# A graph layer and an expert layer on one core: the item bias added on VectorE, another order of the loads, and a second relu on ScalarE

## The chip, the cores and the metric

The kernel runs on one core of one Trainium2 chip. The metric is the device time of one execution in microseconds (us). The core has five engines that run their own queues and meet through semaphores: TensorE (PE; its weight loads are listed as PEld), VectorE (DVE), ScalarE (ACT), GpSimd (POOL) and SyncE (SP), which here issues nearly all transfers (rows named SPq). A transfer counts as landed when its semaphore has risen by 16.

## The reference, cut to what matters

```python
def gnn(user, item_feat, adj, W_item, b_item, W_user, b_user):
    h = item_feat @ W_item.T + b_item              # 10000 x 128
    b = user @ W_user.T + b_user
    return relu(adj @ h + b)                       # adj: 10000 x 10000, f32

x = x + gnn(layernorm(x), ...)
# expert layer on t = layernorm(x): 8 experts, one per token
probs = softmax(t @ gate_w + gate_b)
idx, prb = argmax(probs), max(probs)
# tokens of an expert in order of arrival; at most C = 1563 are kept
hmid = relu(buf @ w1 + b1)                         # 128 -> 512
y = (hmid @ w2 + b2)[idx, pos] * prb * kept        # 512 -> 128
x = x + nan_to_num(y)
```

## The kernel before

**Stage 1, the stream.** The 10000 tokens are worked in 20 blocks of 500 (`u` = 0 to 19). For each block the 10000 x 500 part of the adjacency, transposed on the host, is streamed in 39 chunks of two 128-row tiles (`c` = 0 to 38; 128 x 1000 f32, 512 KB) and a rest of 16 rows. ScalarE rounds a chunk (`split_high`, `a_hi`, L469), VectorE takes the remainder (`split_low`, `a_lo`, L662), and TensorE makes three products for each tile: rounded by rounded h, remainder by rounded h, rounded by remainder of h (L998 to L1000). There are eight buffers for raw chunks (`RAW`), five for the split ones (`SPLIT`): ScalarE may be five chunks ahead of TensorE, SyncE eight chunks ahead of VectorE.

**h is made during block 0.** The items come in 21 units: unit 0 has two tiles of 128 items, units 1 to 19 have four, unit 20 is the rest of 16 (`load_item`, `make_h`, `h_high`, `h_low`). For a unit TensorE first puts the bias into PSUM by a small bf16 matmul of ones with three rows that add up to the bias (L978, the rows made by `bias_parts` on VectorE at the start), then adds the f32 matmuls of the item tiles (L982). ScalarE rounds the unit straight from PSUM (`h_hi`, L462), VectorE subtracts (`h_lo`, L652). Unit 0 and 1 are made ahead of the first product; before the products of each odd chunk `c` comes unit (c + 3) / 2. At most three item units are loaded ahead (`IT`), and two PSUM banks take turns.

**Per block** there are also the statistics and the normalisation of the tokens for the user part (`stats_1`, `std_1`, `norm_1`, `turn_xn1`, `copy_xn1t`, `user_part`), and for the block before: relu, the sum with x, its transposition together with the gate's logits (`turn_x1`), `softmax`, `choose`, `count_rows`, `count`, `place`, `address` and `slots_of`, which give each token its row in a DRAM buffer `slots`. POOL scatters the rows of a block there (`scatter`, L1152, four indirect transfers). Which chunk each step follows is written out by hand (`STEADY`, and `FINAL` for block 19). In block 19 the weights of experts 0 to 2 are loaded too (`load_w`), rounded and subtracted.

**The hand-over.** After the stream SyncE loads rows of experts 0 to 3 from `slots`: first the early groups (`nat_a`), before the last block's tokens are scattered; then, once `tail_i` is known, it writes filler rows behind the filled part of each expert's region (`fill_tail`, L377, two blocks each for experts 0 to 3 and four each for 4 to 7), and then loads the late groups (`nat_b`, L392). Each of these loads first reads its row address from a table in SBUF into a register (`value_load`, L391). The late loads wait for the page table, for the fillers and for the last scatter.

**Stage 2, the experts.** 33 units of 448 columns (23) or 224 (10), listed in `SEQ`. For unit `s`: `turn_x` transposes its rows, `x_high`/`x_low` split them, `up` makes four 128-row parts of the inner layer (12 matmuls), `relu_up` applies bias and relu (`hr`, L565), `split_h` on VectorE rounds parts 0 and 1 (`hh`, a copy, L903) and subtracts (`hl`, L905), `down` multiplies by w2, `y_out` adds the bias (L574), `turn_y` transposes back, `result` scales and adds x (L916), POOL writes the rows to the output by indirect transfers (`write`, L1171). TensorE's order is `up(s)`, `turn_y`, `down(s-1)`, `turn_x(s+2)`; ScalarE's is `relu_up(s)`, `y_out(s-1)`, `x_high(s+2)`; VectorE's is `split_h(s)`, `result`, `x_low(s+2)`.

## Time and profile before

| | us |
|---|---|
| median of 3 runs | 1367.71 (1364.62 to 1368.93) |
| the profiled execution, its time | 1366.93 |
| its span, first to last instruction | 1365.0 |
| its mean granted clock of TensorE | 0.995 |
| busy: PE, PEld, DVE, ACT, POOL | 1332.6, 1082.2, 1205.7, 1014.5, 251.0 |

Durations of the rows below are of this one execution. Starts are counted from the start of its span, which is 1.93 us shorter than its time. A matmul's end is modelled: neighbours overlap in the trace, and the pace of TensorE is read from the distance of their starts.

### The profile page before, as it was taken

To read this page: it belongs to the slowest core of one execution; us is meant where nothing else is said; L and a number is where in the kernel's file an instruction comes from. 1 tells how busy PE (TensorE), PEld (TensorE's weight loads), DVE (VectorE), ACT (ScalarE), POOL (GpSimd) and SP (SyncE) were. 2 spreads that over 40 slices of the span, in tenths; PEclk is the share of its full clock that TensorE was granted. 3 is DMA by queue.
4 is the path that set the end of the run, shared out by engine and by line. 5 is a ranking of instruction groups with operands and counts; after the bars stand their busy time and mean duration, and the time that the engine had idled before them with its cause. 6 is when DMAs were issued, how large, how long until landed. Compare 5 with 4: busy or idle time off the path is not lost. (4 is left out here: it accounts for less than half of the span.)

```text
span 1365.0 us, 19108 instructions
## 1 busy us (share of the span) xinstructions
PE 1332.6 (98%) x6153; PEld 1082.2 (79%) x6153; DVE 1205.7 (88%) x2167; ACT 1014.5 (74%) x1249; POOL 251.0 (18%) x198
## 2 busy tenths in 40 slices
PE   7999999999999999999999999999999998989996
PEld 5778878788888888878888888888887886878885
DVE  5779999999999999999999999999999999856563
ACT  4667788787887878878788787787877877746663
POOL 0000101101011010110101101011011012066776
PEclk9999999999999999999999999999999999989998
DMA  8899999999999999999999999999999999583551
GB/s 285 309 335 378 367 366 400 365 392 378 371 403 363 395 378 369 400 358 390 380 361 401 359 386 383 371 390 364 373 386 368 389 367 394 148 244 118 163 169 35
DMA packets 174529, 462.43 MB, mean 339 GB/s; under 512 B 27013, under 2 KB 65209, under 8 KB 174428
## 3 DMA queue, kind: packets, MB, share of 16 engines
q1 hardware_dynamic: 160604, 449.32, 88.8%
q0 software_dynamic: 13824, 11.88, 2.9%
q8 instruction: 49, 0.80, 0.2%
q14 instruction: 52, 0.43, 0.1%
HBM read 434.48 MB, written 31.52 MB: 341 GB/s over the span
## 5 line engine op out<-in xcount | busy, mean ns | idle before, releaser
L469 ACT ACTIVATE a_hi<-raw 128x1000 fp32r<-128x1000 f32 x780 | 795.8, 1037 | 203.8 <-PE acc L1000 107.1
L662 DVE TENSOR_TENSOR a_lo<-raw,a_hi 128x1000 fp32r<-128x1000 f32 x780 | 896.5, 1193 | 36.1 <-ACT a_hi L469 31.1
L998 PE MATMUL acc<-a_hi,h_hi 128*128 128x500 f32 x1560 | 627.4, 402 | 4.8 <-DVE a_lo L662 4.3
L999 PE MATMUL acc<-a_lo,h_hi 128*128 128x500 f32 x1560 | 610.4, 391 | 0.0
L1000 PE MATMUL acc<-a_hi,h_lo 128*128 128x500 f32 x1560 | 605.7, 388 | 0.0
L998 PEld LDWEIGHTS acc<-a_hi,h_hi 128*128 128x128 f32 x1560 | 294.2, 189 | 87.4 <-DVE a_lo L662 24.0
L1000 PEld LDWEIGHTS acc<-a_hi,h_lo 128*128 128x128 f32 x1560 | 293.8, 188 | 60.3
L999 PEld LDWEIGHTS acc<-a_lo,h_hi 128*128 128x128 f32 x1560 | 293.5, 188 | 57.2 <-issue 4.4
L1152 POOL DMA_INDIRECT slots<-pay,slot_i x80 | 134.0, 1675 | 967.4 <-DVE slot_i L788 892.8
L1171 POOL DMA_INDIRECT out<-nat_b x64 | 66.3, 1036 | 26.5 <-issue 14.6
L574 ACT ACTIVATE yt<-downs,wgt 128x448 f32<-128x448 f32 (+1 forms) x33 | 19.1, 578 | 62.7 <-PE downs L1108 51.0
L895 DVE TENSOR_TENSOR xl<-users,xh 128x448 fp32r<-128x448 f32 (+1 forms) x33 | 18.2, 551 | 51.4 <-ACT xh L556 51.4
L1171 POOL DMA_INDIRECT out<-nat_a x48 | 49.5, 1031 | 21.6 <-issue 13.1
L1108 PE MATMUL downs<-hr,w2r 128*128 128x448 f32 (+1 forms) x132 | 47.6, 482 | 0.0
L565 ACT ACTIVATE hr<-acc,wgt 128x448 f32<-128x448 f32 (+1 forms) x66 | 36.7, 583 | 0.4 <-PE acc L1089 0.4
L462 ACT ACTIVATE h_hi<-items 128x512 fp32r<-128x512 f32 (+2 forms) x21 | 12.0, 573 | 33.3 <-PE items L982 33.2
L565 ACT ACTIVATE hr<-items,wgt 128x448 f32<-128x448 f32 (+1 forms) x66 | 35.9, 578 | 1.2 <-PE items L1089 0.9
L905 DVE TENSOR_TENSOR hl<-hr,hh 128x896 fp32r<-128x896 f32 (+1 forms) x33 | 31.4, 951 | 1.1
L652 DVE TENSOR_TENSOR h_lo<-items,h_hi 128x512 fp32r<-128x512 f32 (+1 forms) x20 | 13.5, 677 | 20.6 <-ACT h_hi L462 20.6
L1108 PEld LDWEIGHTS downs<-hr,w2r 128*128 128x128 f32 x132 | 24.2, 189 | 9.3 <-issue 8.6
L903 DVE CAST hh<-hr 128x896 fp32r<-128x896 f32 (+1 forms) x33 | 19.4, 589 | 13.0 <-ACT hr L565 12.8
L509 ACT ACT_TABLE_LOAD x20 | 25.7, 1283 | 0.4
(135 smaller groups left out, 957.1 us busy)
## 6 DMA issues: line engine op xcount, KB each, us to landing
raw<-adj_main SPq DMA_DIRECT2D x780, 500.0 KB, 7.1
y_all<-yt SPq DMA_DIRECT2D x23, 224.0 KB, 2.0
xt<-x_t SPq DMA_DIRECT2D x20, 250.0 KB, 7.0
early<-item_t SPq DMA_DIRECT2D x19, 256.0 KB, 3.8
xin<-x_in SPq DMA_DIRECT2D x20, 224.0 KB
out<-pay SPq DMA_DIRECT2D x20, 224.0 KB
nat_a<-slots SPq DMA_DIRECT2D x16, 225.8 KB, 3.1
nat_b<-slots SPq DMA_DIRECT2D x16, 225.8 KB, 3.5
```

The costliest lines, as they stand in the source:

```text
L469: nc.scalar.activation(a_hi[n % SPLIT][:], raw[n % RAW][:], ACT.Copy).then_inc(hi_ready, 1)
L509: nc.scalar.activation(ex[:], logit[:], ACT.Exp).then_inc(exp_ready, 1)
L565: nc.scalar.activation(hr[s % HR][:, f, 0:n], ps_1[f][:, 0:n], ACT.Relu, bias=wgt[:, o:o + 1]).then_inc(relu_done, 1)
L662: nc.vector.tensor_tensor(a_lo[n % SPLIT][:], raw[n % RAW][:], a_hi[n % SPLIT][:].bitcast(f32), ALU.subtract).then_inc(lo_ready, 1)
L903: nc.vector.tensor_copy(hh[i][:, :, 0:n], hr[i][:, 0:NS, 0:n]).then_inc(hh_ready, 1)
L905: nc.vector.tensor_tensor(hl[i][:, :, 0:n], hr[i][:, 0:NS, 0:n], hh[i][:, :, 0:n].bitcast(f32), ALU.subtract).then_inc(hl_ready, 1)
L998: nc.tensor.matmul(acc[par], wh, hi, start=(t == 0), stop=False)
L999: nc.tensor.matmul(acc[par], wh, lo, start=False, stop=False)
L1000: last = nc.tensor.matmul(acc[par], wl, hi, start=False, stop=False)
L1108: last = nc.tensor.matmul(o, w2r[i][:, f, :], hr[b][:, f, 0:n], start=False, stop=(f == FC - 1))
L1152: nc.gpsimd.indirect_dma_start(slots, bass.IndirectOffsetOnAxis(ap=slot_i[v % 2][:, j:j + 1], axis=0), pay[v % 2][:, j, :], None, bounds_c ...
L1171: nc.gpsimd.indirect_dma_start(out, bass.IndirectOffsetOnAxis(ap=token, axis=0), row[:, 0:D], None, bounds_check=T - 1, oob_is_err=False). ...
```

## The change

1. *Bias.* The host writes the item bias into all 128 rows of the weights. `bias_parts` and the bias matmul go; `h_add` on VectorE adds the bias while it brings a unit from PSUM to one of two new tiles `h_sum`; `h_high` and `h_low` read `h_sum`. A PSUM bank is free again after `h_add`, not after `h_low`.
2. *Order of block 0.* Units are made one pair of chunks earlier, unit 2 before chunk 1 and unit 3 before chunk 2. ScalarE rounds chunk 0 before unit 0. The gate's column sum (`gate_sum`) and the constants made from it (`constants`) move from the start to chunks 8 and 9, `stats_1` of block 0 to chunk 12.
3. *Loads.* The weights are the first load, with a semaphore of their own; the constants follow with chunk 3, block 0's tokens with chunk 4. A first activation on a small tile (`warm`) stands ahead of ScalarE's wait for the weights. `load_w(0)` moves from chunk 4 of block 19 to chunk 16 of block 18.
4. *Block 19.* `norm_1` follows chunk 32 instead of 30, `turn_xn1` 31 instead of 29, `copy_xn1t` 35 instead of 32, `user_part` 36 instead of 34.
5. *Hand-over.* SyncE reads the eight addresses of the late rows of experts 0 and 1 before it waits for the fillers and the scatter, then issues the eight loads; the fillers of experts 4 to 7 follow after all the late loads. `turn_y(0)`, `result(0)` and POOL's `write(0)` come earlier, `write(0)` ahead of the last scatter.
6. *Experts.* ScalarE writes `hh` itself with a second relu out of PSUM for parts 0 and 1; VectorE's copy goes.

```diff
         def _(sp):
-            sp.dma_start(cst[:], const).then_inc(consts_in, 16)
-            sp.dma_start(wgt[:], weights).then_inc(consts_in, 16)
+            sp.dma_start(wgt[:], weights).then_inc(wgt_in, 16)
...
-                for p in PARTED:
-                    sp.dma_start(xin[par][p], x_v[u, p]).then_inc(x_full[par], 16)
                 for c in range(FULL):
-                    if first and c == 0:
-                        load_item(0)
-                        load_item(1)
-                    elif first and c % 2 == 1 and unit_of(c) + 1 < UNITS:
-                        load_item(unit_of(c) + 1)
+                    if c == (4 if first else 0):
+                        for p in PARTED:
+                            sp.dma_start(xin[par][p], x_v[u, p]).then_inc(x_full[par], 16)
+                    if first:
+                        if c == 3:
+                            sp.dma_start(cst[:], const).then_inc(consts_in, 16)
+                        if c <= 2:
+                            load_item(c)
+                        elif c % 2 == 1 and unit_of(c) + 1 < UNITS:
+                            load_item(unit_of(c) + 1)
...
-                            if c == (4, 22, 30)[e]:
+                            if e >= 1 and c == (22, 30)[e - 1]:
                                 load_w(e)
+                    if u == NB - 2 and c == 16:
+                        load_w(0)
...
             store_y(0)
-            store_y(1)
             wait_alone(sp, tail_ready, 1)
             for e in range(SOON):
                 fill_tail(e, tails_soon)
+            store_y(1)
+
+
+            sp.wait_ge(pages_ready, 1)
+            pages = [(e, g, b, page_of(e, b)) for e in range(2) for g in (2, 3) for b in range(GFIRST[g], GFIRST[g] + GROUPS[g], PAIR)]
             store_y(2)
+            sp.wait_ge(tails_soon, 16 * SOON)
+            sp.wait_ge(scattered[1], 16 * TJ * NB // 2)
+            for e, g, b, page in pages:
+                load_at(page, e, g, b, PAIR)
+            store_y(3)
+            load_pairs(2, (2, 3))
+            store_y(4)
+            load_pairs(3, (2, 3))
+            store_y(5)
             for e in range(SOON, E):
                 fill_tail(e, tails_set)
...
             def h_high(k):
-                act.wait_ge(h_made, k + 1)
+                act.wait_ge(h_added, k + 1)
...
-                    if first and unit_of(c + 1) > unit_of(c):
-                        h_high(unit_of(c + 1))
+                    if first and c <= 2:
+                        h_high(c)
+                    elif first and c % 2 == 0:
+                        h_high(c // 2 + 1)
...
-                    if c == (27 if u < NB - 1 else 32):
+                    if c == (27 if u < NB - 1 else 35):
                         copy_xn1t(u)
...
-            act.wait_ge(consts_in, 32)
             act.wait_ge(set_up, 1)
-            h_high(0)
+            nc.scalar.activation(warm[:], eps[:], ACT.Copy)
+            act.wait_ge(wgt_in, 16)
...
+                    if f < NS:
+                        nc.scalar.activation(hh[s % HR][:, f, 0:n], ps_1[f][:, 0:n], ACT.Relu,
+                                             bias=wgt[:, o:o + 1]).then_inc(hh_ready, 1)
...
+            def h_add(k):
+
+                dve.wait_ge(h_made, k + 1)
+                _, n = unit_tiles(k)
+                rows = P if k < UNITS else RS
+                bias = wgt[0:rows, BITEM:BITEM + D].unsqueeze(1).to_broadcast([rows, n, D])
+                nc.vector.tensor_tensor(h_sum[k % 2][0:rows, 0:n * D].rearrange("p (k d) -> p k d", d=D),
+                                        ps_h[k % 2][0:rows, 0:n * D].rearrange("p (k d) -> p k d", d=D), bias, ALU.add).then_inc(h_added, 1)
...
-            FINAL = dict(add_x1t=6, stats_2=13, norm_2=16, norm_1=30, gate=17, softmax=20, choose=20, count_rows=21,
+            FINAL = dict(add_x1t=6, stats_2=13, norm_2=16, norm_1=32, gate=17, softmax=20, choose=20, count_rows=21,
...
+                    if first and c <= 1:
+                        h_add(c + 1)
+                    elif first and c % 2 == 1 and (c + 3) // 2 <= UNITS:
+                        h_add((c + 3) // 2)
+                    if first and c == 9:
+                        constants()
...
             def split_h(s):
                 n, i = columns(s), s % HR
                 dve.wait_ge(relu_done, s * FC + NS)
+                dve.wait_ge(hh_ready, (s + 1) * NS)
...
-                nc.vector.tensor_copy(hh[i][:, :, 0:n], hr[i][:, 0:NS, 0:n]).then_inc(hh_ready, 1)
-                dve.wait_ge(hh_ready, s + 1)
...
             x_low(3)
+            result(0)
             softmax(v)
...
-                    if first and c % 2 == 1 and unit_of(c) + 1 <= UNITS:
-                        make_h(unit_of(c) + 1)
+                    if first and c in (1, 2):
+                        make_h(c + 1)
+                    elif first and c % 2 == 1 and (c + 5) // 2 <= UNITS:
+                        make_h((c + 5) // 2)
+                    if first and c == 8:
+                        gate_sum()
...
             up(2)
+            turn_y(0)
             down(1)
...
-            for s in range(S):
+            write(0)
+            scatter(NB - 1)
+            for s in range(1, S):
                 write(s)
```

## Rows read from the trace of the kernel before

**Rows 1.** Busy by stretch: length, then PE, PEld, DVE, ACT, POOL, PEclk, DMA, GB/s.

```profile
3.00:10.00 7.00, 1.32 (x5) 1.03 (x6) 3.38 (x16) 0.00 (x0) 0.00 (x0) 1.00 1.04 387
20.00:98.00 78.00, 78.00 (x393) 59.20 (x391) 58.00 (x70) 48.83 (x62) 1.07 (x2) 1.00 0.90 314
605.00:662.00 57.00, 57.00 (x256) 46.44 (x255) 54.68 (x96) 45.49 (x50) 7.56 (x5) 1.00 1.01 382
1112.00:1173.00 61.00, 57.44 (x255) 45.34 (x254) 56.67 (x108) 43.61 (x53) 11.25 (x7) 1.00 0.93 347
1209.60:1215.00 5.40, 5.34 (x24) 5.23 (x25) 2.45 (x7) 2.33 (x5) 3.21 (x4) 0.52 0.88 246
1215.00:1345.00 130.00, 130.00 (x694) 107.72 (x693) 77.17 (x166) 79.36 (x173) 90.87 (x87) 1.00 0.50 147
```

**Rows 2.** L1008 closes a block: its line (first, last start), and block 18's in the timeline.

```profile
L1008 PE MATMUL acc<-a_rest,h_hi x20: 384/387/394, 97.9 to 1173.2; 96*128 96x500 f32 x20
...
1111.73 0.38 PE L1008 MATMUL acc<-a_rest,h_hi 96*128 96x500 f32 x1
```

**Rows 3.** TensorE at the start: start, us, instruction [idle before, its releaser].

```profile
5.17 0.60 PE L1068 MATMUL users<-wgt,cst 128*128 128x8 f32 x2 [5.17 <-DMA wgt<-weights]
9.28 0.36 PE L978 MATMUL items<-b_rows,ones_b 3*128 3x256 bf16 x1 [3.51 <-DVE b_rows L634]
...
14.88 0.76 PE L998 MATMUL acc<-a_hi,h_hi 128*128 128x500 f32 x1 [1.55 <-DVE a_lo L662]
```

**Rows 4.** TensorE: the bias matmul's line from 20 to 98 us, and one unit.

```profile
L978 PE MATMUL items<-b_rows,ones_b x18: 252/385/385, 22.9 to 94.7; 3*128 3x512 bf16 x17, 3*96 3x128 bf16 x1
...
31.19 0.39 PE L978 MATMUL items<-b_rows,ones_b 3*128 3x512 bf16 x1
31.50 1.16 PE L982 MATMUL items<-wgt,early 128*128 128x128 f32 x8
32.42 0.48 PE L998 MATMUL acc<-a_hi,h_hi 128*128 128x500 f32 x1
```

**Rows 5.** Groups of block 0: count, busy us, mean ns, idle before.

```profile
L662 DVE TENSOR_TENSOR a_lo<-raw,a_hi 128x1000 fp32r<-128x1000 f32 x41 | 47.6, 1196 | 5.7 <-ACT a_hi L469 5.7
L469 ACT ACTIVATE a_hi<-raw 128x1000 fp32r<-128x1000 f32 x42 | 41.4, 1031 | 0.0
...
L652 DVE TENSOR_TENSOR h_lo<-items,h_hi 128x512 fp32r<-128x512 f32 x19 | 13.1, 690 | 17.0 <-ACT h_hi L462 17.0
```

**Rows 6.** Waits of TensorE in block 19: us in total, times, longest.

```profile
PE acc L998 <- DVE a_lo L662: 1.5, 3, 0.8
...
PE users L1018 <- DVE xn L689: 0.9, 1, 0.9
PE turned L1033 <- DVE rowsum L760: 0.9, 1, 0.9
```

**Rows 7.** The hand-over: TensorE's wait, SyncE's issues, the last scatter's line.

```profile
1209.66 0.64 PE L1045 MATMUL users<-cst,nat_b 112*128 112x112 f32 x2 [4.15 <-DMA nat_b<-slots]
...
1196.50 5.88 SPq L377 DMA_DIRECT2D slots<-early  x4
1204.10 8.93 SPq L392 DMA_DIRECT2D nat_b<-slots  x8
...
L1152 POOL DMA_INDIRECT slots<-pay,slot_i x4: 1188/1205/1417, 1192.0 to 1196.5; - x4
...
DMA to landing us min/median/max: 4.2/4.3/5.4
```

**Rows 8.** Relus: first unit's in the timeline; groups from 1215 to 1345 us.

```profile
1174.30 1.25 ACT L565 ACTIVATE hr<-items,wgt 128x448 f32<-128x448 f32 x2
...
L565 ACT ACTIVATE hr<-acc,wgt 128x448 f32<-128x448 f32 x38 | 23.7, 636 | 0.0
...
L903 DVE CAST hh<-hr 128x896 fp32r<-128x896 f32 x19 | 12.8, 675 | 9.4 <-ACT hr L565 9.4
```

**Rows 9.** POOL's last write that waited.

```profile
1339.27 0.94 POOL L1171 DMA_INDIRECT out<-nat_b  x1 [0.97 <-DVE nat_b L916]
```

More of the change, by code:

```diff
@@ L31 @@
 RS = 3 * STACK
-PARTS = 3
 HT = 4
@@ L135, in program @@
         ones_b = sb("ones_b", [P, P], bf16)
+        warm = sb("warm", [P, 1])
         tri_b = sb("tri_b", [P, P], bf16)
@@ L178, in program @@
             a_rest = sb("a_rest", [RS, U], f32r)
-            b_part = [sb(f"b_part{i}", [PARTS, D], bf16) for i in range(PARTS)]
-            b_left = [sb(f"b_left{i}", [PARTS, D]) for i in range(PARTS - 1)]
-            b_sum = [sb(f"b_sum{i}", [PARTS, D]) for i in range(PARTS - 1)]
-            b_rows = sb("b_rows", [PARTS, HT, D], bf16)
+            h_sum = [sb(f"h_sum{i}", [P, HT * D]) for i in range(2)]
             xin = [sb(f"xin{i}", [TP, TJ, D]) for i in range(2)]
@@ L458, in h_high @@
             def h_high(k):
-                act.wait_ge(h_made, k + 1)
+                act.wait_ge(h_added, k + 1)
                 at, n = unit_tiles(k)
                 rows = P if k < UNITS else RS
-                nc.scalar.activation(h_hi[0:rows, at * D:(at + n) * D], ps_h[k % 2][0:rows, 0:n * D], ACT.Copy).then_inc(hhi_ready, 1)
+                nc.scalar.activation(h_hi[0:rows, at * D:(at + n) * D], h_sum[k % 2][0:rows, 0:n * D], ACT.Copy).then_inc(hhi_ready, 1)
             def split_high(u, c):
@@ L651, in h_low @@
                     at, n = unit_tiles(k)
-                    nc.vector.tensor_tensor(h_lo[:, at * D:(at + n) * D], ps_h[k % 2][:, 0:n * D], h_hi[:, at * D:(at + n) * D].bitcast(f32),
+                    nc.vector.tensor_tensor(h_lo[:, at * D:(at + n) * D], h_sum[k % 2][:, 0:n * D], h_hi[:, at * D:(at + n) * D].bitcast(f32),
                                             ALU.subtract).then_inc(hlo_ready, 1)
@@ L655, in h_low @@
                     low = h_hi[2 * STACK:RS, KT * D:]
-                    nc.vector.tensor_tensor(low, ps_h[k % 2][2 * STACK:RS, 0:D], low.bitcast(f32),
+                    nc.vector.tensor_tensor(low, h_sum[k % 2][2 * STACK:RS, 0:D], low.bitcast(f32),
                                             ALU.subtract).then_inc(hlo_ready, 1)
@@ L843, in body @@
                     split_low(u, c)
-                    if first and unit_of(c + 1) > unit_of(c):
-                        h_low(unit_of(c + 1))
-                    if c == 2:
+                    if first and c <= 2:
+                        h_low(c)
+                    elif first and c % 2 == 0:
+                        h_low(c // 2 + 1)
+                    if first and c <= 1:
[4 more added lines that the diff above has]
+                        constants()
+                    if c == (12 if first else 2):
                         stats_1(u, par)
@@ L887, in w_low @@
                 nc.vector.tensor_tensor(w2l[i][:], w2r[i][:, 0:NS, :], w2h[i][:].bitcast(f32), ALU.subtract).then_inc(wlo_ready, 1)
-            h_low(0)
+            h_add(0)
             blocks(dve, body)
@@ L972, in make_h @@
                 if k >= 2:
-                    pe.wait_ge(hlo_ready, k - 1)
+                    pe.wait_ge(h_added, k - 1)
                 rows = P if k < UNITS else RS
                 _, n = unit_tiles(k)
-                if k == 0:
-                    pe.wait_ge(b_ready, 1)
-                nc.tensor.matmul(ps_h[k % 2][0:rows, 0:n * D], ones_b[0:PARTS, 0:rows], b_rows[:].rearrange("p k d -> p (k d)")[:, 0:n * D],
-                                 start=True, stop=False)
                 for i in range(n):
@@ L982, in make_h @@
                     last = nc.tensor.matmul(ps_h[k % 2][0:rows, i * D:(i + 1) * D], items, wgt[:, WIT:WIT + D],
-                                            start=False, stop=(i == n - 1))
+                                            start=(i == 0), stop=(i == n - 1))
                 last.then_inc(h_made, 1)
@@ L1065, in body, with gate_sum @@
                 rest_product(u, par)
-            pe.wait_ge(consts_in, 32)
-            nc.tensor.matmul(ps_x1[:, 0:E], cst[:, ONES:ONES + P], wgt[:, GATEW:GATEW + E], start=True, stop=True).then_inc(gate_summed, 1)
+            def gate_sum():
+                pe.wait_ge(consts_in, 16)
+                nc.tensor.matmul(ps_x1[:, 0:E], cst[:, ONES:ONES + P], wgt[:, GATEW:GATEW + E], start=True, stop=True).then_inc(gate_summed, 1)
+            pe.wait_ge(wgt_in, 16)
             make_h(0)
@@ L1112, in turn_y @@
                 pe.wait_ge(yt_ready, s + 1)
+                if s == 0:
+                    pe.wait_ge(shifted_ready, NB)
                 if s == 1:
@@ L1159, in _ @@
             nc.gpsimd.memset(fill[:, :, TOKEN].bitcast(i32), NOWHERE).then_inc(fill_set, 1)
-            for v in range(NB):
+            for v in range(NB - 1):
                 scatter(v)
@@ L1308 @@
     weights[:, WUT:WUT + D] = np.asarray(L0_gnn_W_user).T
-    weights[0:PARTS, BITEM:BITEM + D] = L0_gnn_b_item
+    weights[:, BITEM:BITEM + D] = L0_gnn_b_item
     for i in range(3):
```

64 lines of the change are left out of this document (21 added, 43 removed).

## Prediction

> **What bounds the kernel now.** I read the busy time by stretch first, because the kernel has three stages with different limits. In block 0 TensorE is busy in all of 78 us while VectorE, ScalarE and the transfers have room (58.0, 48.8 and a share of 0.90 at 314 GB/s); in a block of the middle it is busy in all of 57 us and the transfers stand at their ceiling, 1.01 at 382 GB/s; in the expert stage it is again busy throughout, with ScalarE at 79.4 of 130 us [rows 1]. A busy TensorE may still wait, so I looked at when blocks end: the closing product of block 0 starts at 97.9 us, that of block 18 at 1111.73, that of block 19 at 1173.2 [rows 2]. Blocks 1 to 18 thus take 56.3 us on average, block 19 takes 61.5. Block 0 and block 19 are the exceptions, and the change touches both and the hand-over to the experts; blocks 1 to 17 keep their instructions, 18 gains a pair of loads.
>
> **The start.** Before, the constants travel ahead of the weights; TensorE's first work waits for the weights until 5.17 us, then 3.51 us for VectorE's three bias rows (L634), and the first product of the adjacency starts only at 14.88 us, lasting 0.76 us where the one at 32.42 lasts 0.48, the sign of the lower of the two clock levels [rows 3, 4]. In the new order the bytes ahead of the first adjacency chunk are weights (287 KB by their shape), two item tiles (131 KB) and the chunk itself (512 KB): 0.93 MB. The first two loads together, 705 KB, had landed by 5.17 us [rows 3], and the queue moved 387 GB/s once it ran [rows 1], so a landing is about 3.3 us plus bytes over 387 GB/s: weights 4.1, item unit 0 4.4, chunk 0 5.7, item unit 1 6.4. Unit 0 (two tiles) needs TensorE for about 1.2 us at the lower level and unit 1 for 2.1 (four tiles span 0.92 us at the higher level, from 31.50 to the next product at 32.42 [rows 4], and double at the lower). So unit 1 is ready at 8.3, chunk 0 is rounded (1.03 us) and subtracted (1.20) by 8.0 [rows 5], and the first product can start at 8.6, the subtraction of `h_lo` for unit 0 included: 6.3 us earlier. The early activation on the tile `warm` takes the table load into the idle start; it is not counted again.
>
> **The bias matmul.** From its start to the first item tile it costs 0.31 us (31.19 to 31.50), and after the first product 19 of them remain (18 in the stretch of the row, 22.9 to 94.7 us, and the one before) [rows 4]. Gone: 19 x 0.315 = 6.0 us, if TensorE stays the limit. `gate_sum`, which ran before the first unit, now costs its 0.6 us [rows 3] inside the block. So block 0 ends 6.3 + 6.0 - 0.6 = 11.7 us earlier on TensorE's account.
>
> VectorE pays with `h_add` for each unit. No row shows it; the nearest is `h_lo`, as wide and also out of PSUM, at 0.69 us [rows 5], which I take; its bounds are nothing (hidden) and twice that. A pair of chunks with its unit then holds 2 x 1.20 + 2 x 0.69 = 3.8 us of VectorE [rows 5], against TensorE's 71.8 / 17 = 4.2 us less 0.3, so 3.9 [rows 4]. That is close: the statistics, the normalisation and the moved constants (some 4 us together) can't all hide in a margin of 0.1 us a pair, only in the lead of up to five chunks of `a_lo`, which TensorE's own user part and transposes also feed. While `constants` waits for `gate_summed`, `split_low` of later chunks stands behind it, so some of the lead is lost there. I take 1.2 us of stall and keep 0 and 6 as bounds. Transfers: 2 x 512 + 262 KB in 3.9 us is 330 GB/s, below the 387 that the same mixture reached [rows 1]. Block 0: **-10.5 us** (-5 to -12.5).
>
> **Block 19.** Its excess over the others is 5.1 us [rows 2], of which the waits name 1.5 for `a_lo`, 0.9 for `xn` and 0.9 for `rowsum` [rows 6]. `load_w(0)` goes to block 18: 524 KB less among transfers that there deliver 347 GB/s in the mean [rows 1] but are late in its first half, 1.3 us at 387 GB/s. In block 18 the same 1.3 us falls on a queue with a chunk lead of eight; it may cost from nothing to all of it. Moving `norm_1`, `turn_xn1`, `copy_xn1t` and `user_part` two or three chunks later keeps their distances, so it hides the normalisation only as far as VectorE gains lead in two chunks. I take half of the named 3.3 us: **-1.7 us** (0 to -3.3; +1.3 if block 18 pays).
>
> **The hand-over.** TensorE waits 4.15 us at 1209.66 for late rows [rows 7], and in the 5.4 us after that it runs at a granted 0.52, the level of 1.2 GHz for nearly all of it [rows 1]: 5.4 x 0.48 = 2.6 us lost again. SyncE's order sets the wait: four long tail fills from 1196.50 to 1202.4 and only then eight address reads with their loads, 8.93 us together, from 1204.10 [rows 7]. In the new order the long fills stand behind the loads and the reads come first; a read with its load costs 8.93 / 8 = 1.1 us, so eight reads alone take less than 8.9 us; I take 6, since the issue is part of the 1.1. What is late next is the scatter of the last block's rows, whose landing takes 4.2 to 5.4 us after its issue at 1196.5 [rows 7].
>
> The second relu works against this. On ScalarE a pair of 448-column relus takes 1.25 us [rows 8], so a unit carries 1.2 us more. VectorE loses the rounding copy of 0.68 us and waits for four relus instead of two plus the copy: `hl` is ready 2 x 0.61 - 0.68 = 0.5 us later. In the first units there is no lead: unit 0's two relus push `x_high(1)` and thus `up(1)` back by 1.2 us; what follows on ScalarE (`copy_x1`, the square root, the exponential) carries that and unit 1's two short ones (some 0.7 at half the columns), and `result(0)` with its four operations stands ahead of `softmax` on VectorE, where `count` waits for it. I put addresses and scatter 2.2 us later and TensorE 2.8 us behind by the fourth unit. `write(0)` ahead of the scatter fills POOL's wait and costs nothing while it ends by the time the addresses are there. Then the scatter lands at 1203 to 1204 and the first two loads are issued at once. Their flight is at most 4.4 us (before, the second left near 1205.2 and TensorE went on at 1209.66), so they are there by 1208.4. TensorE stopped at 1209.66 - 4.15 = 1205.5 before and arrives 2.8 us later now, at 1208.3. It restarts 1.3 us earlier than before and at 2.4 GHz: -1.3 - 2.6 = -3.9. At the end POOL's writes run without a break from 1339.27 [rows 9], so the end moves with the result that releases that row, 0.5 us later by `hl`. Hand-over and experts: **-3.4 us** (-6.8 with nothing lost on ScalarE, +2 with the rows as late as before and 2 us lost).
>
> **The sum.** -10.5 - 1.7 - 3.4 = -15.6 us, on an execution of 1366.93 us (span 1365.0): 1351.3. The median of the runs shown is 0.8 us above that execution, so I forecast **1352.1 us**.
>
> **Rivals.** *Block 0 is paced by VectorE and ScalarE* (`h_add`, `h_high`, `h_low` in turn): the pair stays at 4.2 us, the 6.0 us of bias matmuls come back less the 1.2 already taken: 1352.1 + 4.8 = 1356.9. For it speaks the margin of 0.1 us, against it that only TensorE was full in that stretch [rows 1].
>
> *The rows stay late*: the address reads or the scatter's 2.2 us use up what the order gains, TensorE waits again and falls to 1.2 GHz: the 3.9 us are gone, 1356.0. For it speaks the slow spacing of the fills, 5.88 us for four [rows 7].
>
> *ScalarE becomes the limit of the experts* (the slower side). Every large unit's 1.2 us would lie on the path, 23 times by the list of units, and 0.7 for the ten small: 1352.1 + 34.6 = 1386.7. It decides from the point where ScalarE is full: 79.4 us of 130 now, plus 38 / 2 = 19 large units at 1.2 and some five small ones at 0.7, is 106 of 130 [rows 1, 8]. So the row speaks against it: some 18% stays free, though in fixed order. The Trainium skill has a rule for this rival, in "ScalarE: Activation LUTs", section "Rules for kernel authors": a relu belongs on VectorE, not on ScalarE. By the section on the cost of ACT_TABLE_LOAD of that page an ACTIVATE with a pointer bias takes 280 ns plus 0.833 ns for each element, which is 653 ns for 448 columns; the trace agrees in size with 636 ns [rows 8]. The trace's free time, not the rule, sets my chance.
>
> *The start doesn't move*: the first product is held by another landing than the weights' and only the bias chain's 3.5 us are won. That is 2.8 us less, 1354.9, inside my range.
>
> **Chances.** Forecast (1347 to 1355) 0.60; block 0 paced by VectorE 0.17; rows late 0.14; start not moved 0.05; ScalarE the limit 0.04. The other cases of the same sign reach to about 1360 where two of them meet, and the bounds of the terms down to 1345; I give 1346.5 to 1360. A measurement of this kernel can tell about 0.3% (4.1 us) from no change. Only the ScalarE rival ends slower; faster 0.94, same 0.03, slower 0.03.
>
> **What will show it.** The first product near 8.6 us and the closing product of block 0 near 87.4; no L978-like matmul between products, and VectorE's `h_sum` rows near 0.69 us; block 19 nearer 59.8 us; no drop of the granted clock after the hand-over, and the wait there under 1 us; ScalarE below 90% of the expert stage with TensorE still full. I am wrong if TensorE shows waits for `a_lo` or `h_lo` all through block 0, if blocks 1 and 2 grow because the transfers no longer have a lead, or if `up` waits for relus in the experts.

## The result, and the profile after

The changed kernel takes 1349.46 us in the median of four runs (1345.02 to 1352.07), the kernel before beside it 1367.88; the ratio is 0.987 (95% interval 0.983 to 0.990). The forecast was 1352.1 (1346.5 to 1360). The profiled execution took 1346.86 us with a span of 1345.0, 20.0 less than the span before; it is one of the faster executions, and by the medians the gain is 18.4 us.

First, where the 20.0 us lie. The closing products of the blocks (timeline of TensorE; block 0, 17, 18, 19) answer to [rows 2]:

```profile
83.36 0.39 PE L1014 MATMUL acc<-a_rest,h_hi 96*128 96x500 f32 x1
...
1040.19 0.39 PE L1014 MATMUL acc<-a_rest,h_hi 96*128 96x500 f32 x1
1097.67 0.38 PE L1014 MATMUL acc<-a_rest,h_hi 96*128 96x500 f32 x1
...
1157.54 0.39 PE L1014 MATMUL acc<-a_rest,h_hi 96*128 96x500 f32 x1
```

| stretch | before | after | difference | forecast |
|---|---|---|---|---|
| to the close of block 0 | 97.9 | 83.4 | -14.5 | -10.5 |
| blocks 1 to 18 | 1013.8 | 1014.3 | +0.5 | 0 (up to +1.3) |
| block 19 | 61.5 | 59.9 | -1.6 | -1.7 |
| from there to the end | 191.8 | 187.5 | -4.4 | -3.4 |

The forecast sum came out 4.4 us short, and 4.0 of that lie in block 0. The views of the same stretches, as in [rows 1] (length, then PE, PEld, DVE, ACT, POOL, PEclk, DMA share, GB/s):

```profile
20.00:83.40 63.40, 62.60 (x338) 53.16 (x337) 62.43 (x89) 46.63 (x58) 1.07 (x2) 1.00 1.01 379
605.00:662.00 57.00, 57.00 (x257) 46.53 (x256) 54.58 (x95) 45.42 (x50) 6.79 (x4) 1.00 1.00 378
1191.50:1196.50 5.00, 5.00 (x31) 4.07 (x31) 2.91 (x9) 3.15 (x10) 3.26 (x3) 1.00 1.07 294
1196.50:1325.00 128.50, 128.50 (x691) 106.96 (x690) 62.62 (x141) 98.23 (x220) 92.07 (x87) 1.00 0.56 161
```

In block 0 VectorE is now busy in 62.4 of 63.4 us and the transfers are at the share of the middle blocks. After the first late rows the granted clock is 1.00, the level of 2.4 GHz, where it was 0.52; in the experts ScalarE has risen to 98 of 128.5 us with TensorE still full.

The start of TensorE's timeline, and one item unit later on, answer to [rows 3, 4]:

```profile
4.08 1.20 PE L988 MATMUL items<-wgt,early 128*128 128x128 f32 x4 [4.08 <-DMA early<-item_t]
7.14 2.08 PE L988 MATMUL items<-wgt,early 128*128 128x128 f32 x8 [1.86 <-DMA early<-item_t]
9.20 0.78 PE L1004 MATMUL acc<-a_hi,h_hi 128*128 128x500 f32 x1
...
23.89 0.39 PE L1006 MATMUL acc<-a_hi,h_lo 128*128 128x500 f32 x1
24.11 1.05 PE L988 MATMUL items<-wgt,early 128*128 128x128 f32 x8
24.92 0.47 PE L1004 MATMUL acc<-a_hi,h_hi 128*128 128x500 f32 x1
```

The unit lies in a gap of 1.03 us between the starts of two products (23.89 to 24.92). Before, the product ahead of the unit of [rows 4] starts here (TensorE's timeline of the kernel before):

```profile
30.87 0.39 PE L1000 MATMUL acc<-a_hi,h_lo 128*128 128x500 f32 x1
```

so that gap was 30.87 to 32.42, 1.55 us. The difference is 0.52, not the 0.315 of the bias matmul's own row: the bias matmul starts 0.32 us behind the product instead of 0.22, and the eight item matmuls take 0.92 us instead of 0.81 (24.11 to 24.92).

VectorE's groups from 13 us to the close of block 0 show the addition beside the two operations of [rows 5]:

```profile
L664 DVE TENSOR_TENSOR a_lo<-raw,a_hi 128x1000 fp32r<-128x1000 f32 x40 | 47.6, 1194 | 0.8 <-ACT a_hi L479 0.7
L647 DVE TENSOR_TENSOR h_sum<-items,wgt 128x512 f32<-128x512 f32 x18 | 12.3, 684 | 1.5 <-PE items L988 1.5
L654 DVE TENSOR_TENSOR h_lo<-h_sum,h_hi 128x512 fp32r<-128x512 f32 x18 | 12.3, 684 | 0.0
```

TensorE waits for VectorE twice between 14 us and the close:

```profile
PE acc L1004 <- DVE a_lo L664: 0.8, 2, 0.6
```

The hand-over, TensorE's wait for `count` and its first two late transpositions, SyncE's short fillers (experts 0 to 3) and first late loads, the last scatter; then the waits of TensorE from the end of the stream to 1325 us ([rows 7] before):

```profile
1173.64 0.22 PE L1039 MATMUL turned<-rowsum,tri_b 125*125 125x8 bf16 x1 [1.38 <-DVE rowsum L762]
1191.60 0.60 PE L1051 MATMUL users<-cst,nat_b 112*128 112x112 f32 x4
1196.55 0.55 PE L1051 MATMUL users<-cst,nat_b 112*128 112x112 f32 x4
...
1176.68 3.72 SPq L378 DMA_DIRECT2D slots<-early  x4
1187.11 0.89 SPq L394 DMA_DIRECT2D nat_b<-slots  x2
1183.74 1.19 POOL L1168 DMA_INDIRECT slots<-pay,slot_i  x1 [0.30 <-issue]
...
PE turned L1039 <- DVE rowsum L762: 1.4, 1, 1.4
PE items L1100 <- issue: 1.2, 1, 1.2
```

No matmul waits for late rows among them, but it is close: a weight load waits 0.3 us for them here, and in the repeated trace of the next section a matmul waits 0.4. Measured from the close of block 19, the first late transposition comes at 34.06 us instead of 36.48 (-2.4), the next one 4.95 us later instead of 7.35 (1217.01 before; -2.4, the clock), and the rest takes 148.45 instead of 147.99 (+0.5).

### The profile page after: what moved, and what is told of

Same layout as the page of the kernel before. It is cut to its first block and busy times, and to the rows that moved or that the text cites. A ratio compares the mean times of both kernels' runs of the same rounds, so it can differ in the third digit from the quotient of the medians.

```text
span 1345.0 us, 19113 instructions
## 1 busy us (share of the span) xinstructions
PE 1318.4 (98%) x6132; PEld 1078.6 (80%) x6132; DVE 1193.1 (89%) x2144; ACT 1042.0 (77%) x1316; POOL 252.8 (19%) x198
## 5 line engine op out<-in xcount | busy, mean ns | idle before, releaser
L1005 PEld LDWEIGHTS acc<-a_lo,h_hi 128*128 128x128 f32 x1560 | 293.5, 188 | 57.1 <-issue 4.4
L1187 POOL DMA_INDIRECT out<-nat_a x48 | 52.3, 1089 | 43.5 <-DVE nat_a L925 29.5
L589 ACT ACTIVATE yt<-downs,wgt 128x448 f32<-128x448 f32 (+1 forms) x33 | 19.1, 580 | 37.4 <-issue 36.4
L578 ACT ACTIVATE hh<-items,wgt 128x448 fp32r<-128x448 f32 (+1 forms) x66 | 38.6, 585 | 1.4 <-PE items L1102 1.1
L580 ACT ACTIVATE hr<-items,wgt 128x448 f32<-128x448 f32 (+1 forms) x66 | 39.0, 590 | 0.0
L988 PEld LDWEIGHTS items<-wgt,early 128*128 128x128 f32 x156 | 21.8, 204 | 8.4 <-DMA wgt<-weights 4.0
L988 PE MATMUL items<-wgt,early 128*128 128x128 f32 x156 | 22.5, 290 | 5.9 <-DMA early<-item_t 5.9
L472 ACT ACTIVATE h_hi<-h_sum 128x512 fp32r<-128x512 f32 (+2 forms) x21 | 12.7, 605 | 19.5 <-DVE h_sum L647 19.5
```

The lines of the kernel that those rows point to most:

```text
L578: nc.scalar.activation(hh[s % HR][:, f, 0:n], ps_1[f][:, 0:n], ACT.Relu, bias=wgt[:, o:o + 1]).then_inc(hh_ready, 1)
L580: nc.scalar.activation(hr[s % HR][:, f, 0:n], ps_1[f][:, 0:n], ACT.Relu, bias=wgt[:, o:o + 1]).then_inc(relu_done, 1)
L988: last = nc.tensor.matmul(ps_h[k % 2][0:rows, i * D:(i + 1) * D], items, wgt[:, WIT:WIT + D], start=(i == 0), stop=(i == n - 1))
L1005: nc.tensor.matmul(acc[par], wh, lo, start=False, stop=False)
L1187: nc.gpsimd.indirect_dma_start(out, bass.IndirectOffsetOnAxis(ap=token, axis=0), row[:, 0:D], None, bounds_check=T - 1, oob_is_err=False). ...
```

## The experiments

Executions of one and the same kernel differ by up to 10 us here (first experiment), so sizes are read from distances inside the traces: the close of block 0, and the time from the close of block 19 to the end, which lies at 187.3 to 187.9 in every kernel that keeps the changed hand-over. Ratios are to the kernel before.

### The changed kernel again

> The changed kernel once more, beside the others, as their base. Its first four times lie at 1345.0, 1346.9, 1352.1 and 1352.1 us. If these are two ways in which the transfers of an execution fall, times near both values come again; if it was the run of the day, they scatter evenly. The closing product of block 0 is expected at 83.4 us and that of block 19 at 1157.5 in either case; if the 5 us lie in the streamed blocks, the closing product of block 19 moves with the time.

Times 1344.55, 1345.06, 1348.01, 1348.37, 1350.09 and 1354.85 us: an even scatter, no two ways. Ratio 0.985 (0.982 to 0.989). Block 0 closes at 83.99, block 19 at 1158.49: of the 1.2 us by which this execution is longer than the first one, 0.9 lies ahead of the close of block 19, and 0.6 of it in block 0 already. In the seven traces that keep the changed block 0 as it is, its first product starts at 9.1 to 10.0 us and it closes at 83.4 to 84.2; that is the base below.

### A bias matmul put back

```diff
+                nc.tensor.matmul(ps_h[k % 2][0:rows, 0:n * D], ones_b[0:3, 0:rows], none_b[:, 0:n * D], start=True, stop=False)
                 for i in range(n):
...
```

> The changed kernel with a bf16 matmul of zeros put ahead of each of the 21 item units again, in the place and the shape of the old bias matmul; VectorE still adds the bias. Theory 1 (a bias matmul costs the distance that it puts between the neighbouring products, 1.55 us before against 1.04 us after, so 0.51 each): block 0 closes 9.7 us later, at 93.1, and the time is near 1359. Theory 2 (it costs only the 0.315 us from its own start to the next start, as the prediction had it): 6.0 us, close at 89.4. Rival (VectorE paces block 0, 64.9 us busy of 66): TensorE has the time free, and block 0 closes within 2 us of 83.4.

Block 0 closes at 91.76, 7.6 to 8.4 us later than the base; ratio 0.992 (0.989 to 0.994). One unit (TensorE's timeline):

```profile
21.99 0.39 PE L1011 MATMUL acc<-a_hi,h_lo 128*128 128x500 f32 x1
22.31 0.39 PE L990 MATMUL items<-none_b,ones_b 3*128 3x512 bf16 x1
22.63 1.16 PE L993 MATMUL items<-wgt,early 128*128 128x128 f32 x8
23.54 0.48 PE L1009 MATMUL acc<-a_hi,h_hi 128*128 128x500 f32 x1
```

The gap is 1.55 us again: theory 1 has the price of one, 0.51. The sum of 9.7 is not reached. In this kernel TensorE no longer waits for `a_lo`; in the changed one its two pauses for it cost 1.1 us from start to start, so that much of the 9.7 fell on time in which TensorE would have waited. The rest of the gap is within the spread of the base. The rival (free time) is out. From 91.76 to the 97.9 of the kernel before 6.1 us are left, nearly the difference of the first products (9.47 here, 14.88 before).

### One relu, the rounding copy on VectorE

```diff
-                    if f < NS:
-                        nc.scalar.activation(hh[s % HR][:, f, 0:n], ps_1[f][:, 0:n], ACT.Relu, bias=...).then_inc(hh_ready, 1)
...
+                nc.vector.tensor_copy(hh[i][:, :, 0:n], hr[i][:, 0:NS, 0:n]).then_inc(hh_ready, 1)
...
```

> The changed kernel with the rounding copy on VectorE again and no second relu on ScalarE. Theory 1 (the second relu costs a little in the first units and at the end, and gives nothing back): the distance from the closing product of block 19 to the first late transposition stays near 34 us, since the late rows set it, or falls by up to 1.5; the end comes 0.5 us earlier; -0.5 to -2 us in all. Rival 1 (the copy taken off VectorE is what lets the addresses come in time): VectorE's chain to the scatter is later by the copies of three units, some 1.8 us, the first late transposition waits again, TensorE drops to 1.2 GHz and it is 2 to 5 us slower. Rival 2: no difference, within 0.3 us by the trace.

Ratio 0.986 (0.982 to 0.989), the same as with two relus. From the close of block 19 to the end 188.4 us, 0.7 to 0.9 more than in the two traces of the changed kernel. TensorE is at the late rows 33.84 us after the close, as in the changed kernel, but waits there (timeline):

```profile
1193.63 0.60 PE L1049 MATMUL users<-cst,nat_b 112*128 112x112 f32 x4 [1.37 <-DMA nat_b<-slots]
```

`up(1)` waits 0.57 instead of 1.17, so the relu's push on the first units is there, and `count` comes 15.5 us after the close instead of 16.1. Why it does not reach the end shows on SyncE: the last scatter lands 28.0 us after the close instead of 29.1, but the eight address reads fill SyncE until 29.4, and the first late load leaves at 30.0 (29.6 in the changed kernel). So the reading ahead takes what one relu gives; one relu without it was not run. None of the sizes expected held; rival 2, no difference, is nearest.

### SyncE's order, in three kernels

Old order (fillers ahead, addresses read with the loads); fillers ahead alone; no reading ahead alone:

```diff
-            pages = [...]
             store_y(2)
+            for e in range(SOON, E):
+                fill_tail(e, tails_set)
             sp.wait_ge(tails_soon, 16 * SOON)
...
-            for e, g, b, page in pages:
-                load_at(page, e, g, b, PAIR)
+            for e in range(2):
+                load_pairs(e, (2, 3))
...
             store_y(5)
-            for e in range(SOON, E):
-                fill_tail(e, tails_set)
```

> The changed kernel with SyncE's old order at the hand-over: the four long fillers ahead of the late loads, and each address read just before its load. Theory (this order made the wait): TensorE waits 3 to 5 us for the first late rows, runs at the lower clock level after it for some 5 us, which loses another 2.5, and the time from the closing product of block 19 to the end is 5 to 7 us longer than the 187.5 us of the changed kernel. Rival (the last scatter sets the late rows, whatever the order): the wait stays below 1 us and the clock does not fall.

> The changed kernel with the four long fillers put back ahead of the late loads, while the eight addresses are still read ahead. Theory 1 (SyncE's issue time sets when the late loads leave): four fillers take 5.9 us of SyncE, the first late load leaves 5 to 6 us later than 29.6 us behind the closing product of block 19, and TensorE waits about 5 us for its rows, as in the kernel with both orders put back (5.5 us), and falls to the lower clock level. Theory 2 (the fillers only cost while their transfers hold up the loads): 1 to 2 us.

> The changed kernel without the reading ahead: each late load reads its address just before it leaves; the long fillers stay behind the loads. In the changed kernel the last scatter leaves 27.4 us behind the closing product of block 19, the eight reads fill SyncE from 24 to 29, and the first late load leaves at 29.6. Theory 1 (the scatter's landing sets the first load, the reads are only time filled): the first load leaves at 28 to 30, the second 1.1 later, and TensorE waits 0.5 to 1.5 us for the first rows instead of 0.2 to 0.4; no or a short fall of the clock. Theory 2 (the reads ahead are what holds the loads up): the first load leaves 1 us or more before 29.6 and TensorE waits no longer than before. Rival, the gain of the prediction (reading ahead is worth 3 us): TensorE waits over 2.5 us.

The long fillers, the late loads and the late transposition of the first and the second, and in the third the first late load and transposition:

```profile
1185.98 6.00 SPq L378 DMA_DIRECT2D slots<-early  x4
1195.21 8.22 SPq L394 DMA_DIRECT2D nat_b<-slots  x8
...
1200.19 1.01 PE L1050 MATMUL users<-cst,nat_b 112*128 112x112 f32 x4 [5.47 <-DMA nat_b<-slots]
```

```profile
1188.68 5.78 SPq L378 DMA_DIRECT2D slots<-early  x4
1194.70 5.81 SPq L394 DMA_DIRECT2D nat_b<-slots  x8
...
1201.40 1.01 PE L1051 MATMUL users<-cst,nat_b 112*128 112x112 f32 x4 [8.89 <-DMA nat_b<-slots]
```

```profile
1187.95 0.35 SPq L394 DMA_DIRECT2D nat_b<-slots  x1
1191.97 0.60 PE L1050 MATMUL users<-cst,nat_b 112*128 112x112 f32 x4
```

Of the last block's four scatters, the time from issue to landing in the first of the three and in the changed kernel (the last of the four is the longest in the first kernel and the shortest in the second):

```profile
DMA to landing us min/median/max: 4.7/5.9/6.9
```

```profile
DMA to landing us min/median/max: 2.9/4.0/4.6
```

From the close of block 19 to the end: 194.7, 197.9 and 187.3 us, against 187.5 changed; ratios 0.990 (0.986 to 0.994), 0.993 (0.990 to 0.996) and, from two runs, 0.986 (0.982 to 0.990). The fillers ahead of the loads bring the wait and the fall of the clock back: granted 0.64 in the 5.4 us behind the wait of the first, 0.71 in the second, 1.00 in the third. Both waits are longer than expected, 5.47 us for 3 to 5 and 8.89 for about 5.

How the fillers do it differs. In the first kernel they are in flight together with the last scatter, which lands 33.1 us after the close instead of 29.1, and the first late load leaves behind that landing, at 34.5. The rival is right that the scatter sets the late rows and wrong that the order does not matter to it. In the second the eight reads put the fillers 5 us later still (30.3 after the close for 25.3); the scatter lands at 29.1 as in the changed kernel, and the loads wait for the fillers' issue until 36.3 and then fly longer, 4.9 us for the first one instead of 3.3.

Without reading ahead nothing is lost: the first load leaves 30.0 us after the close, 3.8 after the last scatter's issue at 1184.14 and 0.9 after its landing, and TensorE does not wait. So theory 1 is right about what sets the load, and its wait of 0.5 to 1.5 us did not come. Reading ahead is worth nothing here, and with the fillers ahead of the loads it makes things worse.

### The fillers moved in the kernel before

```diff
             store_y(2)
-            for e in range(SOON, E):
-                fill_tail(e, tails_set)
...
                     store_y(2 + e)
+            for e in range(SOON, E):
+                fill_tail(e, tails_set)
             sp.wait_ge(tails_set, 16 * (E - SOON))
```

> The kernel before, with one thing of the change alone: the four long fillers of experts 4 to 7 stand behind the sixteen late loads instead of ahead of them. Theory 1 (the fillers' issue alone made the wait): the first late load leaves as soon as the last scatter has landed; TensorE waits less than 1 us for the late rows instead of 4.15, its clock does not fall, and the time from the closing product of block 19 to the end falls from 191.8 us by 5 to 7. Rival (the reading ahead, the earlier writing of unit 0 and the fillers are needed together): it falls by less than 3.

Ratio 0.994 (0.992 to 0.996). Close of block 19, the wait for `count`, and the first late transposition:

```profile
1174.72 0.39 PE L1008 MATMUL acc<-a_rest,h_hi 96*128 96x500 f32 x1
1188.66 0.22 PE L1033 MATMUL turned<-rowsum,tri_b 125*125 125x8 bf16 x1 [0.24 <-DVE rowsum L760]
1206.86 0.55 PE L1045 MATMUL users<-cst,nat_b 112*128 112x112 f32 x4
```

No wait for rows, 32.14 us after the close, and 185.1 us from the close to the end: 6.8 less than before (185.06 for 191.85), theory 1, and 2.4 less than the whole change has. The last scatter lands 3.1 us after its issue here (5.4 before, with the fillers in flight), and the first late load leaves 0.9 us behind that landing. The rest of the change lost time between the close and the late rows: `count` comes 13.9 us after the close here and 16.1 after it in the changed kernel, where it waits 1.38 us for `rowsum`, which stands behind `result(0)` on VectorE, and where `up(1)` waits 0.6 longer. The kernel with one relu parts the two: there `count` comes at 15.5 with `up(1)` as early as here, so 1.6 us of the 2.2 go with the earlier `turn_y(0)` and `result(0)` and 0.6 with the second relu.

### The first weights back in block 19

```diff
-                            if e >= 1 and c == (22, 30)[e - 1]:
+                            if c == (4, 22, 30)[e]:
...
-                    if u == NB - 2 and c == 16:
-                        load_w(0)
```

> The changed kernel with the first pair of expert weights loaded in block 19 again, behind its fifth chunk. Theory 1 (the 524 KB cost the same 1.3 us wherever they fall, since the transfers are at their ceiling in both blocks): block 18 falls from 57.3 to 57.5 to about 56.2 us, block 19 grows from 59.9 to about 61.2, and the time stays. Theory 2 (block 19 is cheaper to load because its other waits cover it): block 19 grows by less than 0.5 and the kernel gains 0.8 us or more. Theory 3 (the later normalisation is what shortened block 19, the load is free): neither changes.

Ratio 0.986 (0.982 to 0.990). Closing products of blocks 17, 18 and 19:

```profile
1039.59 0.39 PE L1012 MATMUL acc<-a_rest,h_hi 96*128 96x500 f32 x1
1095.74 0.38 PE L1012 MATMUL acc<-a_rest,h_hi 96*128 96x500 f32 x1
...
1156.73 0.39 PE L1012 MATMUL acc<-a_rest,h_hi 96*128 96x500 f32 x1
```

Block 18 takes 56.15 us (57.48 changed), block 19 takes 60.99 (59.87): theory 1. The two together are 117.1, against 117.2 and 117.35 in the two traces of the changed kernel: the load costs its 1.1 to 1.3 us in either block.

### The addition done twice

```diff
+                nc.vector.tensor_tensor(h_spare[...], ps_h[k % 2][...], bias, ALU.add)
                 nc.vector.tensor_tensor(h_sum[k % 2][...], ps_h[k % 2][...], bias, ALU.add).then_inc(h_added, 1)
```

> The changed kernel with each bias addition on VectorE done twice, the first into a spare tile: 18 times 0.69 us of VectorE more in block 0, 12.4 us. Theory 1 (VectorE, 64.9 us busy of 66 in block 0, has no room left): block 0 closes 10 to 12 us later, at 94 to 96, with TensorE waiting for a_lo and h_lo. Theory 2 (VectorE was busy only because it ran ahead, TensorE is the limit): block 0 closes within 3 us of 84.

Ratio 0.993 (0.991 to 0.996). Block 0 closes at 91.44, and blocks 1 and 2 take 57.16 and 57.14 us instead of 55.8 and 56.1: of the time added, 7.2 to 8.1 us show in block 0 and about 2 more behind it. By its row an addition takes 0.684 us, but two that follow each other start 0.60 apart, so 10.8 us were added and not 12.4 (timeline of VectorE):

```profile
64.10 0.68 DVE L648 TENSOR_TENSOR h_spare<-items,wgt 128x512 f32<-128x512 f32 x1
64.70 0.68 DVE L650 TENSOR_TENSOR h_sum<-items,wgt 128x512 f32<-128x512 f32 x1
```

TensorE's waits from 14 us to the close:

```profile
PEld acc L1007 <- issue: 11.4, 16, 1.8
PE acc L1007 <- DVE a_lo L667: 5.2, 11, 1.4
```

Nearer theory 1: VectorE's 98% was partly lead, which blocks 1 and 2 live on, but at most 2 us of it were free.

### The item units made a pair later

```diff
-                    if first and c in (1, 2):
-                        make_h(c + 1)
-                    elif first and c % 2 == 1 and (c + 5) // 2 <= UNITS:
-                        make_h((c + 5) // 2)
+                    if first and c % 2 == 1 and (c + 3) // 2 <= UNITS:
+                        make_h((c + 3) // 2)
```

> The changed kernel with TensorE's item units made one pair of chunks later, as before (unit 2 ahead of chunk 1, unit 3 ahead of chunk 3, and so on); the additions, roundings and subtractions keep their places. Theory 1 (making the units earlier lets ScalarE and VectorE run ahead in block 0, and that lead is what shortens blocks 1 and 2 from 57.2 and 57.1 us to 55.8 and 56.1): blocks 1 and 2 go back to about 57 each, ScalarE's waits for the ring of split chunks in block 1 fall from 30 to about 10, and block 0 closes 0 to 3 us later than 84. Theory 2 (blocks 1 and 2 gain from something else, such as the pair of weights first or the moved loads): they stay below 56.5.

Ratio 0.997 (0.995 to 1.000). Block 0 closes at 100.28, 16.1 to 16.9 us later than the base and 2.4 later than with the bias matmuls before. Waits from 14 to 98 us:

```profile
ACT h_hi L472 <- DVE h_sum L647: 35.6, 18, 4.7
PEld acc L1004 <- issue: 18.8, 20, 2.3
DVE h_sum L647 <- PE items L988: 16.9, 16, 2.4
PE acc L1004 <- DVE a_lo L664: 11.7, 17, 1.9
```

The engines wait in a ring: VectorE for the unit, ScalarE for VectorE's sum, TensorE for the chunk that VectorE couldn't split while it waited. This size was in neither theory. On blocks 1 and 2 (57.1 and 56.2) it does not decide. The additions keep the places in VectorE's queue that suit the earlier units, so VectorE meets units that are not made yet; with the additions a pair later too the loss may be smaller, which was not run.

### The start: constants first, and early work on TensorE

```diff
+            sp.dma_start(cst[:], const).then_inc(consts_in, 16)
             sp.dma_start(wgt[:], weights).then_inc(wgt_in, 16)
...
-                        if c == 3:
-                            sp.dma_start(cst[:], const).then_inc(consts_in, 16)
```

> The changed kernel with the constants loaded ahead of the weights again, everything else as changed. 418 KB at the 386 GB/s of the start are 1.1 us. Theory 1 (the order of the bytes sets the start): the first product starts 1.1 us later, at 10.3 instead of 9.2 to 9.4, and block 0 closes up to 1.1 later. Theory 2 (another chain sets the start): no later than 9.6.

```diff
+            idle_work(6)
             pe.wait_ge(wgt_in, 16)
             make_h(0)
+            idle_work(4)
             make_h(1)
```

> The changed kernel with ten 512-column bf16 matmuls of ones into an unused bank on TensorE before the weights are there, six ahead of unit 0 and four ahead of unit 1; their result is not read. In the changed kernel TensorE starts at 4.1 us, and its products go at the pace of the lower clock level until 11.4 to 11.9 us. Theory 1 (the level rises earlier when TensorE works earlier, and TensorE is the limit of block 0): the pace of a product falls from 0.42 to 0.23 us before 9.5 us, and block 0 closes 1 to 2 us earlier, at 81.5 to 83. Theory 2 (VectorE paces the first pairs, 98% busy): the pace rises earlier, but TensorE then waits for a_lo and h_lo, and block 0 closes within 0.5 us of 83.4 to 84.2.

First products, and in the second kernel the next product and a later item unit (timelines):

```profile
10.32 0.79 PE L1003 MATMUL acc<-a_hi,h_hi 128*128 128x500 f32 x1
```

```profile
9.02 0.50 PE L1006 MATMUL acc<-a_hi,h_hi 128*128 128x500 f32 x1
9.35 0.39 PE L1007 MATMUL acc<-a_lo,h_hi 128*128 128x500 f32 x1
17.17 1.05 PE L990 MATMUL items<-wgt,early 128*128 128x128 f32 x7 [1.31 <-DMA early<-item_t]
```

With the constants first the first product starts at 10.32, 1.1 us later than in the first trace of the changed kernel, but only 0.3 later than the latest of the base; block 0 closes at 84.20, the upper end of the base; ratio, from two runs, 0.984 (0.979 to 0.989). Theory 2 (no later than 9.6) does not hold, but with a base that reaches 10.0 the run does not show what the order of the bytes is worth. With early work the products start at the pace of 2.4 GHz at once (0.23 us from 9.35), and block 0 closes at 83.81; ratio 0.985 (0.981 to 0.989). What TensorE won, some 1.4 us, went into a wait of 1.31 us for an item unit's tiles, which neither theory named, and 0.4 for `h_lo`.

Where it goes shows when all nine traces of this stream are laid side by side: that unit's tiles (the fifth load of items) land at 16.3 to 17.5 us in every one, in five of them TensorE waits 0.2 to 1.3 us for them, the first product of chunk 4 starts at 19.1 to 19.9, and the close follows 64.3 to 64.4 us after that. The first products of the nine spread over 1.3 us and the closes over 0.8: of a microsecond at the start a part is lost on the way, and of the one that early work won nothing clear of the spread is left.

## Why the prediction was right, and where its terms were off

The parts that the prediction named are the parts that moved, and of its rivals none came, though the first (block 0 paced by VectorE) came close. Its terms came out as follows.

- **The start.** First product forecast at 8.6 us, measured 9.20 (9.1 to 10.0 in the base): the item tiles of unit 1 came at 7.14, not 6.4. The term was -6.3, the row gives -5.7. That the whole of it counts is borne out by the kernel with the bias matmul put back, whose 6.1 us to the close of the kernel before are nearly this term alone; by the run with early work a further microsecond would have counted for little.
- **The bias matmul** was the mis-sized term: -6.0 forecast, from 0.315 us each. From product to product it cost 0.52, so 17 warm units make -8.8, and the one made at the lower clock level (2.81 us before, 1.44 now) another -1.4: -10.2. Part of that 1.4 is the clock and not the bias matmul: in the repeated trace, where the pace rises later, the same unit takes 1.98. With the start the sum is 1.4 more than the 14.5 measured; the two pauses for `a_lo` (1.1 from start to start), a unit that came late (0.3) and `gate_sum` (0.1, not the 0.6 forecast) stand against it. The step that failed read the price from the matmul's own start to the next start; its neighbours were slower on both sides too.
- **VectorE's addition.** 0.684 us measured for 0.69. The stall of 1.2 was about right (TensorE waits 0.8 us for `a_lo`), and the margin of 0.1 us a pair held by luck. Where nothing else comes between, TensorE's pairs are 3.6 us apart (62.12 to 65.73) and not 3.9, since a bias matmul less is worth 0.52, and VectorE's are 3.4 apart (60.45 to 63.88) and not 3.8, since its next operation starts 0.08 us before the end of the row ahead. The two errors cancel to a margin of 0.2, and the doubled addition shows most of its cost. What the prediction passed over is that this holds only with the units made in step with the additions. The change makes them a pair earlier, and the prediction gave that edit no price; taking it back alone costs 16 us.
- **Blocks 1 to 18** were to stay, with up to +1.3 in block 18. Block 18 paid it in full (57.48 for 56.2 us). Blocks 1 and 2, which the prediction feared might grow, took 55.8 and 56.1 us instead of 57.2 and 57.1, and others took it back; the kernel before with moved fillers had 56.6 and 56.5 there, so a part is scatter, and what gave them the rest is open.
- **Block 19**: -1.6 for -1.7 is luck. The prediction took half of the named waits; 1.1 of it is the load that moved to block 18 and is paid there. By subtraction the later normalisation is left with about 0.5; it was not run alone.
- **The hand-over**: -4.4 for -3.4, in the parts named (restart -2.4 for -1.3, clock -2.4 for -2.6, end +0.5 for +0.5). TensorE comes to the late rows 1.7 us later than before (34.06 for 32.33 us after the close), where 2.8 was forecast, and the scatter lands at 29.1 instead of 29.8 to 30.8. The cause was named only half rightly: the fillers made the wait, through SyncE's issue as forecast and through the flight of the scatter (5.4 us before, 2.9 now), which was not; reading ahead is worth nothing. That `result(0)` ahead of `softmax` holds up `count` was right; the first late transposition comes 1.9 us later than in the kernel with the fillers moved alone.
- **The second relu**: ScalarE 98 of 128.5 us, below the 106 of 130 forecast, and TensorE full. By the rule of the Trainium skill ("ScalarE: Activation LUTs", "Rules for kernel authors") a relu belongs on VectorE and not on ScalarE. Read that way the edit would be a loss, but the runs show neither a loss nor a gain: ratio 0.986 with one relu, 0.985 and 0.987 with two, and the reading ahead hides what one relu gives at the hand-over.

The experiments point to a version that was not run: the changed stream with the hand-over and the experts of the kernel before and the fillers last. By the two traces its end would be 187.5 - 185.1 = 2.4 us earlier, an estimate.

## What to carry to other kernels

Price an instruction that you remove or add by the distance of its neighbours, with and without it, not by its own row. Where one engine's work is given to another, look first whether the receiver gets its input early enough in its queue: here one pair of chunks between making a unit and adding to it decided between -14 and +2 us. When transfers are late, look at what the issuing engine does just before them and at what is in flight together with the transfer that they wait for; moving four low-priority transfers behind them was worth 6.8 us alone.

## What the runs showed of the hardware

- A bf16 matmul of three rows between fp32r products and f32 item matmuls cost 0.1 us more ahead of it and 0.1 more in the eight matmuls behind it (0.92 for 0.81 us), at the same granted clock of 1.00. Why was not tried.
- The granted clock of the views reads 1.00 from 0 to 12 us of the changed kernel (before, from 3.00 to 10.00, in [rows 1]), though the products there go at 0.42 us against 0.23 later. The 224-column matmuls behind the late rows go at 0.21 us where 0.52 is granted (before) and at 0.11 where 1.00 is (changed), nearly the same ratio; so at the start the pace tells the lower level, that column doesn't. Matmuls from 1.45 us on instead of 4.08 brought the pace of 0.23 by 9.35 us; without them the unit at 11.9 us is the first work that is faster (1.02 and 1.57 us in two traces, 1.73 at the lower pace before, from 18.18 us).
- Eight address reads in a row fill SyncE for 5.7 us (from its store at 1181.42 to the next one at 1187.62 in the repeated trace); a load whose address is already read takes 0.5 us (eight in 3.96), one with its read 1.1 (eight in 8.61, without the reading ahead).
- A scatter of the last block's rows landed 2.9 to 3.1 us after its issue with no long fillers in flight (changed; fillers moved alone), and 5.4 and 6.9 us after it with them (before; old order).
